# Packed gate and up products in the first mixture, and an adding scatter in the second

### Which function is being tuned?

```python
def _L0_ffn_ref(hidden_states, gate_w, w_gate, w_up, w_down, sh_gate, sh_up, sh_down):
    TOP_K, CAP_FACTOR = 6, 2
    # B*S = 2048 tokens, D = 512, E = 64 experts, F = 352 hidden, FS = 704 hidden of the shared expert
...
    g = jnp.einsum('ecd,efd->ecf', buf, w_gate)
    u = jnp.einsum('ecd,efd->ecf', buf, w_up)
    eo = jnp.einsum('ecf,edf->ecd', jax.nn.silu(g) * u, w_down)
    gathered = eo[se, pos_c] * (sw * valid.astype(sw.dtype))[:, None]
    y = jnp.zeros_like(x).at[st].add(gathered).reshape(B, S, D)
    return y + _shared_swiglu(hidden_states, sh_gate, sh_up, sh_down)

def _L1_ffn_ref(...):
    # top 2 of 8 experts, 512 hidden; out = sum over the chosen experts of score * expert_out
...
x = x + jnp.tanh(g_ffn[0]) * _L0_ffn_ref(_layernorm(x, axis=-1), ...)
...
x = x + jnp.tanh(g_ffn[1]) * _L1_ffn_ref(_layernorm(x, axis=-1), ...)
```

### Which lines change?

In `experts` gate and up weights lie side by side in one array of 704 columns. The first of an expert's three tiles now holds what was left over: four matmuls of 64 gate and 64 up columns over all tokens (the mixed tile), and a pack of 32 gate and 32 up columns that is multiplied with the first half of the tokens into partitions 0 to 63 of PSUM and with the second half into partitions 64 to 127 (the split tile). Two full tiles of gate and up follow. This first tile takes three activations and three multiplies, and TensorE waits for the parts of `h` one by one. In the shared expert the 704 units are five full tiles and one mixed tile of 64 and 64. In the second mixture the gather of the rows is gone, VectorE only scales, and the store adds in memory.

```diff
-FT0 = [(f, min(P, F0 - f)) for f in range(0, F0, P)]
+FT0 = (F0 + P - 1) // P
+FH, FQ = 64, 32
 FS = 704
-FTS = [(0, P), (P, P), (2 * P, P), (3 * P, P), (4 * P, 96), (4 * P + 96, 96)]
+FTS = FS // P
...
-        wg = ph.sb("wg", [P, DC, FS])
-        wu = ph.sb("wu", [P, DC, FS])
+        wgu = ph.sb("wgu", [P, DC, 2 * FS])
...
-            sp.dma_start(wg[:, :, :], d["sh_gate"].rearrange("(c p) f -> p c f", p=P)).then_inc(weights_in, 16)
-            sp.dma_start(wu[:, :, :], d["sh_up"].rearrange("(c p) f -> p c f", p=P)).then_inc(weights_in, 16)
-            for k, (f, n) in enumerate(FTS):
-                sp.dma_start(wd[0:n, k, :], d["sh_down"][f:f + n, :]).then_inc(weights_in, 16)
+            sp.dma_start(wgu[:, :, :], d["sh_gate_up"].rearrange("(c p) f -> p c f", p=P)).then_inc(weights_in, 16)
+            sp.dma_start(wd[:, 0:FTS, :], d["sh_down"][0:FTS * P, :].rearrange("(k p) d -> p k d", p=P)).then_inc(weights_in, 16)
+            sp.dma_start(wd[FH:P, FTS, :], d["sh_down"][FTS * P:FS, :]).then_inc(weights_in, 16)
...
+                    if k < FTS:
+                        act.activation(sg[k % 2][:, :], pg[k % 2][:, :], ACT.Silu).then_inc(silu_ready, 1)
+                    else:
+                        act.activation(sg[k % 2][FH:P, :], pg[k % 2][0:FH, :], ACT.Silu).then_inc(silu_ready, 1)
...
+                if k < FTS:
+                    dve.wait_ge(up_done, n * FTS + k + 1)
+                dve.wait_ge(silu_ready, n * NF + k + 1)
+                if k < FTS:
+                    dve.tensor_tensor(h[:, k, :], sg[k % 2][:, :], pu[k % 2][:, :], ALU.mult).then_inc(h_ready, 1)
+                else:
+                    dve.tensor_tensor(h[FH:P, k, :], sg[k % 2][FH:P, :], pg[k % 2][FH:P, :], ALU.mult).then_inc(h_ready, 1)
...
-                for w, psum, done in ((wg, pg, gate_done), (wu, pu, up_done)):
+                for g, psum, done in ((0, pg, gate_done), (1, pu, up_done))[:2 if k < FTS else 1]:
+                    f = (2 * k + g) * P
                     for c in range(DC):
-                        mm = pe.matmul(psum[k % 2][0:m, :], w[:, c, f:f + m], t.xt[:, c, ds(n * NTOK, NTOK)], start=(c == 0), stop=(c == DC - 1))
+                        mm = pe.matmul(psum[k % 2][:, :], wgu[:, c, f:f + P], t.xt[:, c, ds(n * NTOK, NTOK)], start=(c == 0), stop=(c == DC - 1))
                     mm.then_inc(done, 1)
...
+                    for k in range(NF):
+                        r = slice(0 if k < FTS else FH, P)
+                        mm = pe.matmul(po[s % 2][:, :], h[r, k, s * P:(s + 1) * P], wd[r, k, :], start=(k == 0), stop=(k == NF - 1))
...
-        NF = len(FT0)
-        wg = [ph.sb(f"wg{p}", [P, DC, F0]) for p in range(2)]
-        wu = [ph.sb(f"wu{p}", [P, DC, F0]) for p in range(2)]
+        NF = FT0
+        NW = 4
+        HN, H0, HS = NF + 2, (1, 2, 5), (1, 4, 5)
+        wgu = [ph.sb(f"wgu{p}", [P, DC, 2 * F0]) for p in range(2)]
...
-                    sp.dma_start(wg[p][:, :, :], d["w_gate"][ds(e, 1), :, :, :].rearrange("o p c f -> (o p) c f")).then_inc(weights_in[p], 16)
-                    sp.dma_start(wu[p][:, :, :], d["w_up"][ds(e, 1), :, :, :].rearrange("o p c f -> (o p) c f")).then_inc(weights_in[p], 16)
-                    for k, (f, m) in enumerate(FT0):
-                        sp.dma_start(wd[p][0:m, k, :], d["w_down"][ds(e, 1), f:f + m, :].rearrange("o f d -> (o f) d")).then_inc(weights_in[p], 16)
+                    sp.dma_start(wgu[p][:, :, :], d["w_gate_up"][ds(e, 1), :, :, :].rearrange("o p c f -> (o p) c f")).then_inc(weights_in[p], 16)
+                    sp.dma_start(wd[p][FQ:P, 0, :], d["w_down"][ds(e, 1), 0:FQ + FH, :].rearrange("o f d -> (o f) d")).then_inc(weights_in[p], 16)
+                    for k in range(1, NF):
+                        sp.dma_start(wd[p][:, k, :], d["w_down"][ds(e, 1), k * P - FQ:(k + 1) * P - FQ, :].rearrange("o f d -> (o f) d")).then_inc(weights_in[p], 16)
...
-                    for k, (f, m) in enumerate(FT0):
+                    for k in range(NF):
                         u = NF * e + k
                         act.wait_ge(gate_done, u + 1)
-                        act.wait_ge(h_ready, u + 1)
+                        act.wait_ge(h_ready, HN * e + H0[k])
                         q = (NF * p + k) % 2
-                        act.activation(sg[q][0:m, 0:w], pg[q][0:m, 0:w], ACT.Silu).then_inc(silu_ready, 1)
+                        if k:
+                            act.activation(sg[q][:, 0:w], pg[q][:, 0:w], ACT.Silu).then_inc(silu_ready, 1)
+                            continue
+                        act.activation(sg[q][FH:P, 0:w], pg[q][0:FH, 0:w], ACT.Silu).then_inc(silu_ready, 1)
+                        act.wait_ge(up_done, u + 1)
+                        for n in range(2):
+                            at = FH * n + FQ
+                            act.activation(narrow[p][at:at + FQ, 0:w // 2], pu[q][FH * n:FH * n + FQ, 0:w // 2], ACT.Silu).then_inc(silu_ready, 1)
...
+                dve.memset(wd[p][0:FQ, 0, :], 0.0).then_inc(h_cleared, 1)
+            dve.wait_ge(h_cleared, 4)
...
-                    for k, (f, m) in enumerate(FT0):
+                    for k in range(NF):
                         u = NF * e + k
                         q = (NF * p + k) % 2
-                        dve.wait_ge(up_done, u + 1)
-                        dve.wait_ge(silu_ready, u + 1)
-                        dve.tensor_tensor(h[p][0:m, k, 0:w], sg[q][0:m, 0:w], pu[q][0:m, 0:w], ALU.mult).then_inc(h_ready, 1)
+                        dve.wait_ge(silu_ready, HN * e + HS[k])
+                        if k:
+                            dve.wait_ge(up_done, u + 1)
+                            dve.tensor_tensor(h[p][:, k, 0:w], sg[q][:, 0:w], pu[q][:, 0:w], ALU.mult).then_inc(h_ready, 1)
+                            continue
+                        dve.tensor_tensor(h[p][FH:P, k, 0:w], sg[q][FH:P, 0:w], pg[q][FH:P, 0:w], ALU.mult).then_inc(h_ready, 1)
+                        for n in range(2):
+                            dve.wait_ge(silu_ready, HN * e + 2 + n)
+                            at = slice(FH * n + FQ, FH * (n + 1))
+                            dve.tensor_tensor(h[p][FQ:FH, k, w // 2 * n:w // 2 * (n + 1)], narrow[p][at, 0:w // 2], pu[q][at, 0:w // 2], ALU.mult).then_inc(h_ready, 1)
...
-                    for k, (f, m) in enumerate(FT0):
-                        u = NF * e + k
+                    for k in range(NF):
                         q = (NF * p + k) % 2
-                        pe.wait_ge(h_ready, u + 1)
+                        f = 2 * P * k - (FH if k else 0)
+                        pe.wait_ge(h_ready, HN * e + H0[k])
                         for c in range(DC):
-                            mm = pe.matmul(pg[q][0:m, 0:w], wg[p][:, c, f:f + m], xt[p][:, c, 0:w], start=(c == 0), stop=(c == DC - 1))
+                            mm = pe.matmul(pg[q][:, 0:w], wgu[p][:, c, f:f + P], xt[p][:, c, 0:w], start=(c == 0), stop=(c == DC - 1))
                         mm.then_inc(gate_done, 1)
-                        for c in range(DC):
-                            mm = pe.matmul(pu[q][0:m, 0:w], wu[p][:, c, f:f + m], xt[p][:, c, 0:w], start=(c == 0), stop=(c == DC - 1))
+                        if k:
+                            for c in range(DC):
+                                mm = pe.matmul(pu[q][:, 0:w], wgu[p][:, c, f + P:f + 2 * P], xt[p][:, c, 0:w], start=(c == 0), stop=(c == DC - 1))
+                        else:
+                            for c in range(DC):
+                                for n in range(2):
+                                    mm = pe.matmul(pu[q][FH * n:FH * (n + 1), 0:w // 2], wgu[p][:, c, f + P:f + P + FH],
+                                                   xt[p][:, c, w // 2 * n:w // 2 * (n + 1)], start=(c == 0), stop=(c == DC - 1))
                         mm.then_inc(up_done, 1)
...
-                    pe.wait_ge(h_ready, 2 + NF * (e + 1))
+                    pe.wait_ge(h_ready, H0[2] + HN * e)
                     for s in range(n):
                         pe.wait_ge(eo_ready, CT * e + s + 1)
-                        for k, (f, m) in enumerate(FT0):
-                            mm = pe.matmul(po[(CT * p + s) % 2][:, :], h[p][0:m, k, s * P:(s + 1) * P], wd[p][0:m, k, :], start=(k == 0), stop=(k == NF - 1))
+                        for k in range(NF):
+                            if s == 0 and k:
+                                pe.wait_ge(h_ready, H0[2] + HN * e + k)
+                            mm = pe.matmul(po[(CT * p + s) % 2][:, :], h[p][:, k, s * P:(s + 1) * P], wd[p][:, k, :], start=(k == 0), stop=(k == NF - 1))
...
-                pool.sem_inc(adding, 1)
-                for s in range(JT):
-                    pool.indirect_dma_start(out=before[p][:, s, :], out_offset=None, in_=out_rows,
-                                            in_offset=bass.IndirectOffsetOnAxis(ap=token[p][:, s:s + 1], axis=0),
```

(76 more changed lines are left out.)

### Where does the old version spend its time?

One profiled execution on the slowest core, in us unless ns is written; L12 is line 12 of the kernel. 1 busy time (PEld: TensorE's weight loads), 2 busy tenths in 40 slices (PEclk: granted clock), 3 DMA queues, 4 the chain that ended last, 5 costly groups with the idle time before them and its releaser, 6 DMA issues. The chain is left out here.

```text
span 2969.7 us, 52469 instructions
## 1 busy us (share of the span) xinstructions
PE 2705.7 (91%) x15206; PEld 1853.8 (62%) x15207; DVE 1281.7 (43%) x3890; ACT 1039.0 (35%) x3134; POOL 1172.7 (39%) x1639
## 2 busy tenths in 40 slices
PE   7899979999999999998599998999999865999997
PEld 3464437777777767776476676766766552555554
DVE  5641111121111111111377878878778743333433
ACT  1120001111111111111288877777788810112211
POOL 1125702222322323222366766757757514122222
PEclk9989999999999999999799999999999955999999
DMA  6597627777777777775815516426335008354552
GB/s 246 208 418 302 254 74 212 224 225 223 242 216 222 238 200 220 223 228 144 234 57 120 140 43 140 120 62 141 87 69 143 2 2 301 117 172 162 179 191 76
DMA packets 211789, 510.66 MB, mean 172 GB/s; under 512 B 29284, under 2 KB 72548, under 8 KB 201376
## 3 DMA queue, kind: packets, MB, share of 16 engines
q1 hardware_dynamic: 153744, 361.44, 38.1%
q0 software_dynamic: 38032, 89.79, 11.8%
q10 hardware_dynamic: 19840, 57.32, 5.6%
HBM read 330.76 MB, written 184.52 MB: 174 GB/s over the span
## 5 line engine op out<-in xcount | busy, mean ns | idle before, releaser
L1175 POOL TENSOR_SCALAR q_prob<-q_prob,q_norm 128x256 f32<-128x256 f32 x1024 | 493.5, 500 | 307.8 <-DVE q_norm L1409 307.8
L762 POOL DMA_INDIRECT rows_added<-e_eo,e_back x129 | 200.0, 1551 | 732.6 <-DVE e_eo L862 693.2
L920 PE MATMUL e_po<-e_wd,e_h 128*128 128x512 f32 (+1 forms) x774 | 343.5, 593 | 1.2 <-issue 0.7
L368 PE MATMUL q_tps<-g_ident,q_prob 128*128 128x128 f32 x2048 | 279.0, 279 | 59.3 <-POOL q_prob L1175 57.9
L905 PE MATMUL e_pg<-e_xt,e_wg 128*128 128x224 f32 (+6 forms) x1536 | 312.3, 346 | 4.8 <-DVE e_h L856 3.4
L799 ACT ACTIVATE e_sg<-e_pg 128x192 f32<-128x192 f32 (+6 forms) x192 | 66.2, 347 | 714.9 <-PE e_pg L905 526.2
L908 PE MATMUL e_pu<-e_xt,e_wu 128*128 128x224 f32 (+6 forms) x1536 | 310.3, 345 | 0.0
L368 PEld LDWEIGHTS q_tps<-g_ident,q_prob 128*128 128x128 f32 x2048 | 220.6, 141 | 125.9 <-POOL q_prob L1175 106.6
L905 PEld LDWEIGHTS e_pg<-e_xt,e_wg 128*128 128x128 f32 (+1 forms) x1536 | 268.0, 182 | 49.3 <-issue 33.7
L1300 ACT ACTIVATE q_prob<-q_masked,q_ntop 128x256 f32<-128x256 f32 x512 | 256.3, 502 | 107.1 <-DVE q_ntop L1407 106.1
L908 PEld LDWEIGHTS e_pu<-e_xt,e_wu 128*128 128x128 f32 (+1 forms) x1536 | 267.0, 182 | 14.0 <-issue 1.3
(11 more groups left out here) (250 smaller groups left out, 4053.5 us busy)
## 6 DMA issues: line engine op xcount, KB each, us to landing
e_wg<-in_w_gate SPq DMA_DIRECT2D x64, 704.0 KB, 4.3
e_wu<-in_w_up SPq DMA_DIRECT2D x64, 704.0 KB, 6.3
expert_slots<-z_zero SPq DMA_DIRECT2D x32, 1160.0 KB, 30.0
e_xs<-expert_slots ACTq DMA_DIRECT2D x63, 580.0 KB, 6.9
e_wd<-in_w_down SPq DMA_DIRECT2D x128, 256.0 KB, 8.1
q_ks<-split SPq DMA_DIRECT2D x128, 256.0 KB, 5.5
x_wgu<-in_gate_up SPq DMA_DIRECT2D x15, 2048.0 KB, 9.3
split<-q_high SPq DMA_DIRECT2D x80, 256.0 KB, 2.7
```

The costliest lines, as they stand in the source:

```text
L368: mm = pe.transpose(psum[:, c * P:(c + 1) * P], src[:, c * P:(c + 1) * P], t.ident[:, :])
L762: pool.indirect_dma_start(out=d["y"], out_offset=bass.IndirectOffsetOnAxis(ap=back[p][:, s:s + 1], axis=0), in_=eo[p][:, s, :], in_offset= ...
L920: mm = pe.matmul(po[(CT * p + s) % 2][:, :], h[p][0:m, k, s * P:(s + 1) * P], wd[p][0:m, k, :], start=(k == 0), stop=(k == NF - 1))
L1175: pool.tensor_scalar(half, half, norm[(b * NU + u) % NN][:, k:k + 1], 1.0, ALU.mult, ALU.mult).then_inc(prob_ready, 1)
```

### What were the times without the change?

| | before |
| --- | --- |
| time, median of 3 runs | 2966.88 us (2965.48 to 2970.03) |
| profiled execution: time, span | 2971.41 us, 2969.7 us |
| busy over the span: TensorE, its weight loads, VectorE, ScalarE, GpSimd | 91%, 62%, 43%, 35%, 39% |
| mean granted TensorE clock | 0.955 |
| shared expert, stretch in which the products run | about 270 to 430 us |
| 64 experts | 446 to 1410 us |
| second mixture's jobs | 2515 us to the end |
| VectorE waiting for the gathered rows in the second mixture | 27.6 us in 3 places |

### Faster or slower?

The edit cost 0.65% of the run time.

The changed kernel takes 2988.9 us (median of 4, 2988.35 to 2990.52) against 2968.45 us before; the ratio is 1.0065, 95% interval 1.0053 to 1.0077. It is slower by 0.65%, where 2911 us was forecast.

What follows compares the result with a forecast made beforehand. TensorE was taken to bound the first mixture. From 2967 us, 44 (64 experts), 11 (shared expert) and 4 (second mixture) come off, giving 2908; 3 us left for small operations and stores make 2911 us, range 2895 to 2942.

Steps and rivals of the forecast that it cites:

- The rival: Second mixture, posed for the experiments: adding stores, 1.54 us to issue against 1.00, hold the jobs back; no chance given.
- strongest way to the other side: First mixture: split halves run in turn, 1.8 us for 1.62, longer chain adds 0.5 us; 2995 us, slower given 0.04.
- The split halves run side by side: First mixture's split tile: two column halves overlap, eight pairs of about 0.12 us make 0.94 us an expert.
- What the packing spares in the 64 experts: First mixture, TensorE: fewer third-tile instructions spare 0.68 us an expert, 44 us over 64.
- The forecast had left 3 us: First mixture: allowance for small activations and multiplies and for an expert's stores ending inside a shorter period, 3 us for both.
- What the packing spares in the shared expert: Shared expert: eight instructions fall away in each of four blocks, 14.4 us; net gain 11 us.
- the last activation: Shared expert: no longer hidden under up products, it returns about 0.8 us a block.
- The second mixture's store: Second mixture: dropping the gathers gains 4 us, with the slower adding store at the end set against it.

### Why was the prediction wrong?

The prediction was 2911 us (2895 to 2942), faster with a chance of 0.92. Measured were 2988.9 us against 2968.45 us, slower. Two things were wrong in it: it had no term for where code comes to lie, worth 38 us, and it took the gain of the packing about three times too large (44 us forecast in the 64 experts and 11 us in the shared expert, 13.4 and 5.1 us measured). Each alone would have been enough to miss the range: 38 us more than 2911 us are 2949 us, and with the loop moved to a better place the changed kernel still took 2950.4 us.

**The main cause of the slowdown is where VectorE's code came to lie.** The change made VectorE's program 36 instructions longer ahead of the loop over the second mixture's jobs. At its new place the loop of 322 instructions is loaded again at every turn: the trace has 24 packets of code between 2640 and 2940 us where the kernel before had 1, and from the third turn on VectorE stands still for 4.5 to 8.7 us at each. TensorE in turn waits 32.8 us for VectorE's results there, 3.9 us before. With 60 instructions added that never run, and nothing else, the changed kernel took 2950.4 us instead of 2988.9 us and the packets were gone; with 83 such instructions the kernel before took 3018.9 us instead of 2971.2 us and had 24 of them. The rival, that the adding stores hold the jobs back, falls: they took 8.7 us to land in the run with 60 added instructions and 9.1 us in the changed kernel, and with gather and plain store put back the kernel took 2997.4 us. The prediction took the second mixture to gain 4 us and counted only its stores and waits. It had no term for code in its sum, nor in its strongest way to the other side, which was that the split tile's halves run one after the other. That is the step of the prediction that failed and turned a gain into a loss.

The Trainium skill, page "Runtime: NRT & Kernel Launch", section "Instruction fetch mechanics", states a mechanism of this kind: "A taken branch whose target isn't in the current 2-page window forces a DMA fetch of the target page before execution can continue". The runs agree that a loop's branch back can cost a load of code (24 packets against 1). That page of the Trainium skill gives blocks of 16 KiB, 256 instructions, and two of them at a time. The packets on this queue are 8 KB, and no run shows how many make a block. An estimate from that page of the Trainium skill and the counts: if 58 to 70 instructions stand ahead of VectorE's program on the chip, two blocks hold the loop where it begins at instruction 4709, 4806 or 4808, the three kernels that load no code at each turn, and don't where it begins at 4745, 4747 or 4793, the three that do. Where the blocks begin was not measured.

Why a stop is so long is open. SyncE starts 3 MB of expert weights at 2635.11 and 2635.64 us, at the moment at which VectorE needs its code (2635.7), and the weights take some 9 and 15 us to land. That the code waits behind them can be part of it, but not all: at the last turn the last weights had been started at 2917.7 us, none are in flight, and VectorE still stands 4.7 us (to 2956.1 us). Of the five turns with weights in flight four took 8.2 to 8.7 us and one 4.5 us. How much of a stop is the weights' doing, no run shows.

**The split halves run side by side: right.** 0.94 us an expert were forecast, 61.4/64 = 0.96 us measured.

**What the packing spares in the 64 experts: right in kind, three times too large.** 44 us were forecast, 0.68 us an expert; the stage from its first transpose to the next attention shortened by 991.1 - 977.7 = 13.4 us. Two terms were mis-sized. An expert on 224 tokens, TensorE, kernel before:

```profile
810.99 1.68 PE L905 MATMUL e_pg<-e_xt,e_wg 128*128 128x224 f32 x8
812.50 1.68 PE L908 MATMUL e_pu<-e_xt,e_wu 128*128 128x224 f32 x8
814.01 1.68 PE L905 MATMUL e_pg<-e_xt,e_wg 128*128 128x224 f32 x8
815.53 1.68 PE L908 MATMUL e_pu<-e_xt,e_wu 128*128 128x224 f32 x8
817.04 1.68 PE L905 MATMUL e_pg<-e_xt,e_wg 128*96 128x224 f32 x8
818.55 1.68 PE L908 MATMUL e_pu<-e_xt,e_wu 128*96 128x224 f32 x8
820.07 1.04 PE L368 MATMUL e_tp<-g_ident,e_xs 128*128 128x128 f32 x8
```

One on as many tokens in the changed kernel:

```profile
797.34 1.68 PE L926 MATMUL e_pg<-e_xt,e_wgu 128*128 128x224 f32 x8
798.94 0.99 PE L935 MATMUL e_pu<-e_xt,e_wgu 128*64 128x112 f32 x16
799.86 1.78 PE L926 MATMUL e_pg<-e_xt,e_wgu 128*128 128x224 f32 x8
801.48 1.68 PE L930 MATMUL e_pu<-e_xt,e_wgu 128*128 128x224 f32 x8
802.99 1.68 PE L926 MATMUL e_pg<-e_xt,e_wgu 128*128 128x224 f32 x8
804.50 1.68 PE L930 MATMUL e_pu<-e_xt,e_wgu 128*128 128x224 f32 x8
806.02 1.04 PE L369 MATMUL e_tp<-g_ident,e_xs 128*128 128x128 f32 x8
```

From start to start, eight instructions take 1.51 us, 189 ns each (and 1.30 us on 192 tokens). The forecast took 203 ns, the busy time over all shapes divided by the count; on 224 tokens that way gives 57.0/272 = 210 ns, because each group counts with 1.68 us, a tail included that runs under the next group. And going into the 64-column tile and out of it costs 0.1 us each time: 1.60 and 1.62 us for the full groups on either side of it. The sum is 9.08 us before and 8.68 us after, 0.40 us spared where 0.68 was forecast; an expert on 192 tokens has a period of 13.53 us instead of 13.83. At 0.30 to 0.40 us, 64 experts give 19 to 26 us. From transposes to transposes, 50 of the 63 periods do spare 0.3 to 0.5 us each, 18.3 us together; the other 13 lose 3.5 us between them. A part of that is the longer chain of the first tile (three activations, three multiplies): it holds TensorE up in four places, 7.3 us in all, where the multiplies of the kernel before held it up in two, 3.4 us. The forecast had left 3 us for it and for the stores together. The rest was not traced.

**What the packing spares in the shared expert: right in kind, too large.** 11 us were forecast; from its first product to the first transpose of the experts the kernel gained 7.5 - 2.4 = 5.1 us, some 1.2 us a block. The eight instructions of a block fell away, 3.4 us where 3.6 us were forecast, and the last activation showed, 0.6 us where 0.8 us were forecast. Not forecast: the down products went from 20.7 us to 22.2 us a block. That alone is 6 us in four blocks. Their last tile now has 64 rows, where it had 96. Weight loads around it, changed kernel:

```profile
341.39 0.19 PEld L665 LDWEIGHTS r_po<-r_wd,r_h 128*128 128x128 f32 x1 [0.24 <-issue]
342.34 0.29 PEld L665 LDWEIGHTS r_po<-r_wd,r_h 64*128 64x128 f32 x2 [0.76 <-issue]
343.39 0.30 PEld L665 LDWEIGHTS r_po<-r_wd,r_h 128*128 128x128 f32 x2 [0.76 <-issue]
```

The load before a change of the tile's height starts 0.76 us after the last one, not 0.24 us: it is no longer hidden under the matmul ahead of it.

**The second mixture's store: right in kind, the size not certain.** 4 us were forecast for dropping the gather. With the loop out of the way the jobs took 450.5 us with the adding store and 456.1 us with gather and plain store, and the kernels 2950.4 and 2953.9 us; the ranges of these two overlap, so the gain is small and not certain.

**That nothing else in the program would change** was assumed without being written down. In the experts themselves little did: the granted clock was 0.99 and 0.98, the DMA share 0.74 and 0.75.

### What carries over to other kernels?

A long loop with branches can stay loaded or be loaded again at every turn, by where it lies in its engine's program. Here that went for a loop of some 320 instructions, and 36 instructions ahead of it turned it. So an edit ahead of such a loop can make the kernel faster or slower by more than the edit is worth. Look at the packets of the instruction queues in a steady loop of both kernels; if one has them and the other has not, move the code by instructions that never run before judging the change. Take the cost of an instruction in a row of equal ones from start to start, not from busy time by count, and price each change between full and half tiles on top.

### What did the runs show of the hardware that was not expected?

- The position of VectorE's loop alone, all instructions that run being the same but for one branch, moved the time by 48 us (2971.2 to 3018.9 us) in one kernel and by 38 us (2988.9 to 2950.4 us) in the other.
- Where code loads hold an engine up, the profile calls the wait "issue" (47.9 us, 11.3 us without the loads) or names a DMA that had nothing to do with it (37.7 us on a plain store, gone when the code was moved).
- A group of eight instructions on 224 tokens takes 1.51 us from start to start, and 1.60 to 1.62 us next to a tile of 64 columns; a weight load next to a tile of 64 rows starts 0.76 us after the last one instead of 0.24 us.
- The adding indirect store takes 1.54 us to issue and 9.1 us to land, against 1.00 us to issue and some 7.5 us to land for the plain one, and in these jobs none of that shows in the time (450.5 us with it, 456.1 us with gather and plain store).
